# Attention and depthwise convolution on one core: U from the half Gram matrix, symmetrised after S by a 32x32-block transpose

**Profile.** How to read it: one execution, slowest core, us unless ns; L and a number is a source line. 1 busy time by engine, 2 the same in 40 slices (tenths; PEclk the granted TensorE clock), 3 DMA queues, 4 the chain that set the end, 5 groups by cost and what they waited for, 6 DMA issues and landing times.

```text
span 523.7 us, 10806 instructions
## 1 busy us (share of the span) xinstructions
PE 497.8 (95%) x3486; PEld 437.9 (84%) x3486; DVE 426.6 (81%) x1134; ACT 325.4 (62%) x841; POOL 204.7 (39%) x110
## 2 busy tenths in 40 slices
PE   2899899999999999999999997999999999999995
PEld 2578688787878887787888776989999999999995
DVE  4876977887787788778777548599999999999995
ACT  1457366556646655664665454477888888887860
POOL 3101552464265346426533545333341624334230
PEclk9999999999999999999999998699999999999998
DMA  7632022022102202220000000117253452725335
GB/s 248 162 104 81 1 82 80 2 81 82 48 33 80 80 3 77 80 69 12 1 1 1 1 15 22 35 21 218 72 153 110 110 152 69 216 71 153 111 111 151
DMA packets 52804, 41.88 MB, mean 80 GB/s; under 512 B 12146, under 2 KB 46526, under 8 KB 52766
## 3 DMA queue, kind: packets, MB, share of 16 engines
q1 hardware_dynamic: 52780, 41.57, 27.8%
HBM read 24.63 MB, written 17.05 MB: 80 GB/s over the span
## 4 chain that ended last, share of the span: by engine, by line
PE 85%; DVE 7%; issue 2%; DMA 2%; ACT 1%; SPq 1%; POOL 1%; DVEq 0%; POOLq 0%
PE bank L956 19%; PE bank L1061 11%; PE bank L1063 10%; PE bank L1062 9%; PE bank L939 9%; PE bank L1024 6%; PE bank L888 5%; PE bank L991 5%; PE bank L1001 3%; PE bank L1015 3%; PE bank L901 2%; PE bank L980 1%; PE bank L984 1%; DVE yT L862 1%; DVE band L690 1%
## 5 line engine op out<-in xcount | busy, mean ns | idle before, releaser
L505 ACT ACTIVATE band<-bank,edge 128x192 f32<-128x192 f32 x488 | 154.1, 531 | 40.3 <-PE bank L1063 31.4
L1061 PE MATMUL bank<-yT,band 128*128 (+1 forms) x512 | 106.6, 291 | 4.5 <-POOL yT L467 3.4
L467 POOL TENSOR_TENSOR yT<-yT,soft_room 128x2048 f32 (+3 forms) x18 | 67.5, 3751 | 109.9 <-DMA soft_room<-shift_rows 109.1
L1063 PE MATMUL bank<-yT,band 128*128 (+1 forms) x512 | 101.0, 280 | 0.0
L1062 PE MATMUL bank<-yT,band 128*128 (+1 forms) x512 | 97.7, 273 | 0.0
L423 POOL TENSOR_TENSOR band<-yT 128x2048 f32 (+1 forms) x14 | 50.4, 3600 | 116.4 <-ACT yT L518 116.4
L956 PE MATMUL bank<-nt_room,band 128*128 128x256 f32 x352 | 84.6, 380 | 0.5 <-ACT yT L518 0.5
L1061 PEld LDWEIGHTS bank<-yT,band 128*128 128x128 f32 x512 | 79.6, 196 | 6.5 <-issue 5.2
L1062 PEld LDWEIGHTS bank<-yT,band 128*128 128x128 f32 x512 | 79.9, 197 | 0.0
L1063 PEld LDWEIGHTS bank<-yT,band 128*128 128x128 f32 x512 | 79.8, 197 | 0.0
L862 DVE TENSOR_TENSOR yT<-yT,weights 128x512 f32 x64 | 74.8, 1170 | 0.0
(11 more groups left out here) (115 smaller groups left out, 727.1 us busy)
## 6 DMA issues: line engine op xcount, KB each, us to landing
out<-yT SPq DMA_DIRECT2D x15, 1024.0 KB, 5.8
yT<-in_x SPq DMA_DIRECT2D x10, 1024.0 KB, 5.5
band<-in_x SPq DMA_DIRECT2D x5, 1024.0 KB, 5.5
weights<-table_rows SPq DMA_DIRECT2D x16, 256.0 KB, 3.5
soft_room<-shift_rows SPq DMA_DIRECT2D x16, 128.0 KB, 6.2
band<-in_x SPq DMA_DIRECT2D x2, 512.0 KB, 4.5
out<-yT SPq DMA_DIRECT2D x2, 512.0 KB, 3.8
taps<-book_wide SPq DMA_DIRECT2D x12, 24.5 KB
```

Source lines behind the costliest of these rows:

```text
L467: return pool.tensor_tensor(own, own, shifts[:, u, chans, images].rearrange("p c b -> p b c").unsqueeze(3) .to_broadcast([P, images.stop - ...
L505: ins = nc.scalar.activation(dst, src, ACT.Copy, scale=keep)
L1061: T.matmul(dst[:, c, :, :], band[:, par, CB + ch, :], src, start=True, stop=False)
L1063: ins = T.matmul(dst[:, c, :, 0:HG - 1], band[:, par, ch, :], src[:, :, 1:HG], start=False, stop=True)
```

**Starting point.**

- time, median of 3 (lowest, highest): 524.68 us (523.31, 525.08)
- profiled execution: time, span: 525.85 us, 523.7 us
- TensorE (PE) busy: 497.8 us (95%)
- VectorE (DVE) busy: 426.6 us (81%)
- ScalarE (ACT) busy: 325.4 us (62%)
- GpSimd (POOL) busy: 204.7 us (39%)
- mean granted TensorE clock: 0.984
- chain that ended last: PE 85%, DVE 7%, issue 2%, DMA 2%

**Computes.**

```python
# _gn: group norm with 32 groups of 8 channels, no affine part
def attention(embedx, W_qkv, b_qkv, W_proj, b_proj):        # embedx (16, 256, 32, 32)
    p = einsum('oc,bchw->bohw', W_qkv, embedx) + b_qkv      # q = k = v = p
    ph = p.reshape(b, 8, 32, hw)                            # 8 heads of 32 channels
    att = softmax(einsum('bhdn,bhen->bhde', ph, ph) * hw ** -0.5, axis=-1)
    out = einsum('bhde,bhen->bhdn', att, ph).reshape(b, c, h, w)
    return einsum('oc,bchw->bohw', W_proj, out) + b_proj
x = x + attention(_gn(x), ...)
x = x + depthwise_conv_7x7(_gn(x), codebook[_IDX] * _SIGNS) + bias
```

**Patch.** z is no longer transposed on TensorE nor completed by VectorE. U is made from z itself, so S is the half whose sum with its transpose is wanted. The two terms that are added to S are halved by halving the scale of w (N / 2), with the last use of w doubled (2 / N). In the softmax VectorE adds `diag` to S as before, then writes the transpose of each 32x32 block of the result into `diag` and adds it. U moves ahead of the w matmul and of `x1(1)` on TensorE, its copy goes ahead of that of w on ScalarE, and `x1(2)` stands undivided behind S.

```diff
-STAT_LINKS, PARTS_LINKS, MIX_LINKS, SOFT_LINKS, TABLE_LINKS = 11, 4, 1, 3, 9
+STAT_LINKS, PARTS_LINKS, MIX_LINKS, SOFT_LINKS, TABLE_LINKS = 11, 4, 1, 5, 9
...
@@ ScalarE, step
                 copy_out(0)
-                act.wait_ge(wbc_done, i + 1)
-                nc.scalar.activation(w_bc, CW[:, C:2 * C], ACT.Copy, scale=float(N)).then_inc(w_out, 1)
-                copy_out(1)
                 act.wait_ge(u_done, i + 1)
                 nc.scalar.activation(u_sb, UX[:, :].rearrange("p (h c) -> p h c", h=CH), ACT.Copy).then_inc(u_out, 1)
+                act.wait_ge(wbc_done, i + 1)
+                nc.scalar.activation(w_bc, CW[:, C:2 * C], ACT.Copy, scale=N / 2.0).then_inc(w_out, 1)
+                copy_out(1)
                 if more:
                     normalise(i + 1, nxt, 0)
                     normalise(i + 1, nxt, 1)
@@ VectorE, step
-                    V.scalar_tensor_tensor(beta[:, :, :], CW[:, 0:CH * B].rearrange("p (h b) -> p h b", h=CH), 1.0 / N,
+                    V.scalar_tensor_tensor(beta[:, :, :], CW[:, 0:CH * B].rearrange("p (h b) -> p h b", h=CH), 2.0 / N,
                                            mean_bp[:, :, :], ALU.mult, ALU.add).then_inc(beta_ready, 1)
...
-                def whole_gram():
-
-                    dve.wait_ge(zt_done, i + 1)
-                    V.tensor_tensor(gram, GB[:, :].rearrange("p (h c) -> p h c", h=CH), z_sb, ALU.add).then_inc(gram_out, 1)
-
-
...
-                if only(i, 0):
-                    whole_gram()
-                elif stage_a:
+                if stage_a and stage_b:
                     half_gram(1)
                 if more:
                     group_stats(i + 1, ins)
-                if stage_a and stage_b:
-                    whole_gram()
...
                     soft.link(V.tensor_tensor(att, SN[:, 0:C].rearrange("p (h e) -> p h e", h=CH), diag[:, :, :], ALU.add))
+                    soft.link(V.transpose(diag[:, :, :].rearrange("p h e -> p (h e)"), att.rearrange("p h e -> p (h e)")))
+                    soft.link(V.tensor_tensor(att, att, diag[:, :, :], ALU.add))
                     soft.link(V.tensor_reduce(smax, att, AX.X, ALU.max))
@@ TensorE, step
                 pe.wait_ge(z_out, i * 2 + 2)
                 for m in range(CH):
                     for k in range(CH):
-                        ins = T.transpose(GB[:, m * C + k * P:m * C + (k + 1) * P], z_sb[:, k, m * P:(m + 1) * P], ident[:, :])
-                ins.then_inc(zt_done, 1)
+                        ins = T.matmul(UX[:, m * C:(m + 1) * C], z_sb[:, k, m * P:(m + 1) * P], wqT_sb[:, k, :],
+                                       start=(k == 0), stop=(k == CH - 1))
+                ins.then_inc(u_done, 1)
 
                 pe.wait_ge(diag_ready, i + 1)
                 T.matmul(CW[:, C:2 * C], ones[:, :], diag[:, :, :].rearrange("p h c -> p (h c)"), start=True, stop=True)\
                     .then_inc(wbc_done, 1)
                 x1(1)
-
-                pe.wait_ge(gram_out, i + 1)
-                for m in range(CH):
-                    for k in range(CH):
-                        ins = T.matmul(UX[:, m * C:(m + 1) * C], gram[:, k, m * P:(m + 1) * P], wqT_sb[:, k, :],
-                                       start=(k == 0), stop=(k == CH - 1))
-                ins.then_inc(u_done, 1)
-                x1(2, range(0, 1))
 
                 pe.wait_ge(u_out, i + 1)
@@ after S
                 ins.then_inc(s_done, 1)
-                x1(2, range(1, 2))
+                x1(2)
                 x1(3, range(0, 1))
```

More of the change, by code:

```diff
@@ L154, in build @@
         xcT = carve(HG * C).bitcast(F16).rearrange("p (k t c) -> p k t c", k=HG, t=2)
-        z_sb, gram, u_sb, bt_sb = (halves(carve(CH * C)) for _ in range(4))
+        z_sb, _, u_sb, bt_sb = (halves(carve(CH * C)) for _ in range(4))
         xc = [halves(carve(CH * N)), halves(carve(CH * N)), halves(slab(B - 1, CH * N))]
@@ L249, in build @@
         gram_done, hl_out, z_out = sem("gram_done"), sem("hl_out"), sem("z_out")
-        zt_done, gram_out, w_ready, w_out = sem("zt_done"), sem("gram_out"), sem("w_ready"), sem("w_out")
+        w_ready, w_out = sem("w_ready"), sem("w_out")
         cols_done, diag_ready, wbc_done, wbc_out = sem("cols_done"), sem("diag_ready"), sem("wbc_done"), sem("wbc_out")
```

**Forecast.** The prediction took TensorE to bound the attention stage, with VectorE's softmax chain hidden. A new wait of 1.1 to 1.5 us less 0.43 saved, over 14 images, adds 10 to 15 us: 537 us, range 528 to 544.

**After the run.** New time over old: 1.0036, so close to no change.

The changed kernel takes 526.48 us (median of 18 runs, 524.42 to 528.76); the kernel before, measured beside it, takes 525.07 us (18 runs, 523.31 to 526.27). The ratio is 1.0036, with a 95% interval of 1.0021 to 1.0050: slower by 1.4 us by the medians and by 1.9 by that ratio, where 12 us were forecast. The profiled execution took 526.36 us with a span of 524.2 us and a granted TensorE clock of 0.989.

The account below looks back on a forecast made before the run.

Parts of the forecast that it names:

- four transposes less save TensorE 0.43 us an image: Attention stage, TensorE: taking the four transposes of z off it saves 0.43 us an image, about 7 us over 16.
- the late w eats VectorE's slack of 0.86 us, so that the softmax opens 0.15 us late: VectorE ahead of the softmax: w arrives 1.0 us later, using up 0.86 us of slack; opening about 0.15 us late.
- the two operations cost 0.9 to 1.0 us: Softmax on VectorE: a transpose and an addition of 128x256 before the maximum add about 0.9 to 1.0 us with gaps.
- the copy of B comes late too and lengthens the wait: ScalarE behind B: its shifted chain delays the copy of B too, counted in a wait of about 1.1 to 1.5 us.
- the wait of 1.1 to 1.5 us: TensorE's wait for the normalised attention, copy of B counted; less 0.43, an image takes 0.7 to 1.1 us more.
- 14 images lose and that the first and last come out even: Attention stage: 14 of 16 images lose 10 to 15 us in all; the first and last come out even.
- the convolution is untouched: Convolution behind the attention stage: the change leaves it untouched.

**Why the prediction was wrong: the direction was right, the wait was sized too long, and the ends were left out.**

The prediction said 537 us (528 to 544), and 86 in 100 for slower. The kernel got slower, but by 1.4 us and not 12, to 526.48 us.

**The main cause.** In the 12 steady images (3 to 14, counted from 0) TensorE was the limit before, at 18.24 us each. The change takes work worth about half a microsecond off TensorE, and makes it wait for the normalised attention ahead of B, the product of the attention and the output weights: 0.48 to 0.92 us in most images, 9.8 us in all, where it waited 0.6 us in all before. That wait takes back more than the saving: 18.66 us an image. It comes from two delays on VectorE, one behind the other: the bias row w is copied 0.90 us later after the start of the Gram matmuls (7.59 instead of 6.69 us), and the block transpose and second addition take 0.94 us (176.31 to 177.25). With the order of w and U put back alone the kernel took 519.34 us (18.01 us an image), and with the two operations left out alone 517.12 us (17.75); before, on the same chip, 524.25. The two operations put into the old kernel alone took 530.71 us (18.78). So, by the means of images 3 to 14: less work on TensorE -0.49, the two operations behind it +0.26, the late w on top of them +0.65; the sum is +0.42 us an image.

**The step that four transposes less save TensorE 0.43 us an image: about right.** The runs show 0.49; a hint of the rest is the copy of U, which TensorE's weight loads waited 0.23 us for before, and not in the new order.

**The step that the late w eats VectorE's slack of 0.86 us, so that the softmax opens 0.15 us late: the right mechanism, 0.3 us too much.** In the traced steady image it opens 0.14 us early, 10.98 us after the Gram start where it was 11.12. The delay of w was 0.90 us and not 1.0, and by the square sums just ahead of the softmax 0.81 (10.39 instead of 9.58). The slack was 0.95 and not the 0.86 us of idle: the opening sum starts 0.59 us after the start of square sums that are 0.68 long, as two operations in a row overlap. So the normalised attention, forecast 1.1 us later, came 0.78 later (14.61 us after the Gram start instead of 13.83).

**The step that the two operations cost 0.9 to 1.0 us: right.** The transpose took 0.45 us and the addition 0.42, 0.94 with the gaps.

**The step that the copy of B comes late too and lengthens the wait: wrong.** It added some 0.15 to 0.5 us. In the traced image the copy of B ended just ahead of the last matmuls, which started 1.84 us after B; before it was 1.73. ScalarE made up for the delay: from the first exponential to the copy of B it took 2.82 us, where it took 3.21 before, with a wait of 0.17 us for TensorE in it that is gone. B's four matmuls, which start after a wait, are listed with 1.13 us instead of 1.03, and this 0.10 us is what stands behind B. So the wait of 1.1 to 1.5 us was 0.65 us of idle in that image, or 0.92 by starts (B 0.82 us later than with the two operations left out, and the 0.10); less the saving of 0.49, this is the 0.42 us an image where 0.7 to 1.1 were forecast.

**The step that 14 images lose and that the first and last come out even: wrong.** Twelve images lost, 5.04 us. The others gained. Image 1 took 0.35 us less (no square sums stand in VectorE's way there), the last image 0.45, and the work up to image 1 took 0.41, most of which (0.33) came ahead of the first Gram matmul, where other traces of the same code differ as much. Image 2 took 1.40 less, by an accident that the rows of one steady image could not show. In the kernel before, a tiny addition on VectorE of image 2 starts 0.06 us after a long one of GpSimd, and ends with it; the start of the chain is late and TensorE waits 1.42 us. These rows are of the kernel before (start us, us), with GpSimd's three additions in one row, of which the first takes 2.35 us:

```profile
54.46 4.21 POOL L414 TENSOR_TENSOR band<-band 128x1024 f32<-128x1024 f32 x3
54.52 2.31 DVE L732 TENSOR_TENSOR columns_room<-columns_room 128x2 f32<-128x2 f32 x1
```

In the changed kernel VectorE comes first by 0.14 us, and takes 0.16:

```profile
53.76 0.16 DVE L732 TENSOR_TENSOR columns_room<-columns_room 128x2 f32<-128x2 f32 x1
...
53.90 4.22 POOL L414 TENSOR_TENSOR band<-band 128x1024 f32<-128x1024 f32 x3
```

That this 1.40 us went to the changed kernel is luck: nothing in the change aims at which of the two additions starts first. 5.04 less 2.61 is the 2.43 us by which the attention stage ends late. Counted from the first Gram matmul it is 2.76 us.

**The step that the convolution is untouched: wrong.** Its work is untouched, its start and its clock are not. In the two traces the 2.43 us became 1.91 at the first convolution matmul (325.09 instead of 323.18), as two products on VectorE ahead of it took 0.45 us less (2.64 instead of 3.09): a GpSimd addition started 0.17 us behind them before and 0.51 us ahead of them now, which may be the reason and was not tried. After TensorE's wait ahead of the convolution, the profiled run of before did its first matmuls at a granted clock of 0.50, 1.2 GHz, for some 13 us; in the changed kernel the half clock lasted from about 325.5 to 329 us, and came once more for some 3 us at 339. The matmul that sums the squares, on which the scales of the convolution depend, so let VectorE go on at 330.46 instead of 330.17 us, 0.3 us late. That pair of runs shows more of it than the medians: the profiled run of before had a mean granted clock of 0.984 and took 525.85 us, above its median, and of 22 other runs of that kernel whose clock is on record 20 had 0.987 to 0.992. Over all runs 1.4 us of the loss were left by the medians (1.9 by the ratio). With 14 matmuls on constants put into that wait in both kernels, so that the clock stays full over the first convolution matmuls, 2.62 us were left by the medians and 3.06 by the means, near the 2.76 and 2.81 us that the attention stage costs in the two pairs of traces. The intervals with and without these matmuls overlap, so how much of the loss the clock hides over many runs stays open.

The Trainium skill ("TensorE: Matmul & The Clock Gate", Part 1) says of the matmuls that a kernel runs at half clock after its start that their number differs from run to run of the same kernel. The runs here, behind a later wait, look alike: the changed kernel's 18 runs have a mean granted clock of 0.983 to 0.993, with 528.53 and 524.42 us at these two ends.

**What to carry to other kernels.**

An operation that moves from a full engine to one that has slack is paid in the longest chain, not in busy time: add up all that the change puts into that chain, its changes of order too, and compare with the slack of the one wait that ends it. Here, of two delays of about 0.9 us, the late copy alone made TensorE wait for nothing and the two added operations alone took back 0.26 of the 0.49 us that an image saved, but the two together took back 0.91; keeping the old order of the copies turned a loss of 1.4 us into a gain of 4.9 us. Before multiplying a steady image by the number of images, look at the starts of all of them, and at what the stage behind does when the one ahead ends earlier or later.

**What the runs showed of the hardware.**

- A VectorE addition of 128x2 elements with both inputs in SBUF took 0.16 us when it started ahead of a GpSimd addition, and 2.31 us when it started 0.06 us behind one that took 2.35 us. Other traces show the same: 2.30 us with w copied first, 2.31 us with the transpose and addition left out, both just behind the GpSimd addition, and 0.16 us ahead of it with the two operations put into the old kernel. The Trainium skill ("SBUF — State Buffer", section "SBUF: two separate sides") says that GpSimd and VectorE share one pair of ports, which a VectorE operation with two SBUF inputs needs while GpSimd reads SBUF, and which goes to whoever starts first for its whole instruction; the rows agree.
- A 32x32-block transpose of 128x256 fp32 took 0.45 us on VectorE, and 0.24 to 0.25 us for 128x64. The Trainium skill ("VectorE: DVE Perf Modes", section "The three transpose paths") has 311 ns for bf16 of 128x128; no run here has that case.
- 14 matmuls on constants in a wait of 3.4 us kept TensorE's granted clock at 1.00, 2.4 GHz, through the first convolution matmuls in the traces of both kernels (0.37 us a pair of them where 0.61 us was seen at half clock) and made the old kernel 1.8 us faster.
- With those matmuls in place the clock fell again behind the next wait of 2.9 us in both kernels (to 0.81 and 0.72 in a stretch of 6 us). What that costs was not tried.
